# A graph network with expert layers on one core: the result gathered in an internal tensor and copied to the output at the end

## The diff under test

`keep_x2`, the adds and the spare rows go to a new internal DRAM tensor `x2_kept` of 3328 rows in the place of `out`. `out` gets 3125 rows instead of 3328. When all adds have landed, SyncE's queue copies rows 0 to 1663 and the last 5 rows from `x2_kept` to `out`, ScalarE's queue rows 1664 to 3119. Each copy is one DMA from DRAM to DRAM, seen as pieces of 13 whole rows (39936 B); each engine waits for its own. The host's slice of the result falls away; it is not in the device time.

```diff
--- before.py
+++ after.py
@@ -41,6 +41,7 @@
 TOP = 2
 PIECES = F // P + 2 * EX
 NS = (TOP * N + EX * (P - 1)) // P
+COPY = 13
 AHEAD_X = 4
 NO_NODE = -1.0
 SLOPE = 0.2
@@ -102,6 +103,7 @@
         edges = nc.dram_tensor("edges", (ET, 2 * P), I32, kind="Internal").ap()
         table = [nc.dram_tensor(f"table{l}", (NPAD, D + h), F32, kind="Internal").ap() for l, h in enumerate(HEADS)]
         normed = nc.dram_tensor("normed", (NPAD, D), F32, kind="Internal").ap()
+        x2_kept = nc.dram_tensor("x2_kept", (NPAD + P, D), F32, kind="Internal").ap()
         local = nc.dram_tensor("local", (V, P), BF16, kind="Internal").ap()
         mixed = [nc.dram_tensor(f"mixed{l}", (NPAD, D), F32, kind="Internal").ap() for l in range(3)]
 
@@ -209,6 +211,7 @@
         s_up = sem("s_up"); s_gelu = sem("s_gelu"); s_hTp = sem("s_hTp"); s_hT = sem("s_hT"); s_down = sem("s_down")
         s_y = sem("s_y"); s_added = [sem("s_added0"), sem("s_added1")]
         s_spare = sem("s_spare"); s_gated = sem("s_gated"); s_gates_p = sem("s_gates_p"); s_gates = sem("s_gates")
+        s_out_sp = sem("s_out_sp"); s_out_act = sem("s_out_act")
         s_dve = sem("s_dve"); s_acts = sem("s_acts"); s_pool = sem("s_pool"); s_den = sem("s_den"); s_tick_act = sem("s_tick_act"); s_tick_dve = sem("s_tick_dve")
 
         flat_PS = PS[:, :, :].rearrange("p b n -> p (b n)")
@@ -363,6 +366,15 @@
         def erm_flat(l):
             return erm[:, :, :].rearrange("p b h -> p (b h)")[:, 0:NB * 2 * HEADS[l]]
 
+        def out_rows(a, z):
+
+            at = slice(a * 16 * COPY, min(z * 16, N // COPY) * COPY)
+            return out[at, :].rearrange("(a r) d -> a (r d)", r=COPY)
+
+        def kept_rows(a, z):
+            at = slice(a * 16 * COPY, min(z * 16, N // COPY) * COPY)
+            return x2_kept[at, :].rearrange("(a r) d -> a (r d)", r=COPY)
+
         block = ctx.enter_context(nc.Block())
 
 
@@ -377,7 +389,7 @@
             sp.dma_start(edges[ET - 1:ET, 0:NE - full], src[full:NE].rearrange("(t e) -> t e", t=1)).then_inc(s_pad, 16)
             sp.dma_start(edges[ET - 1:ET, P:P + NE - full], dst[full:NE].rearrange("(t e) -> t e", t=1)).then_inc(s_pad, 16)
             sp.wait_ge(s_const, 3)
-            sp.dma_start(out[NPAD:NPAD + P, :], x[0:P, :]).then_inc(s_spare, 16)
+            sp.dma_start(x2_kept[NPAD:NPAD + P, :], x[0:P, :]).then_inc(s_spare, 16)
             pad = P - (NE - full)
             sp.dma_start(edges[ET - 1:ET, NE - full:P], src_k[0:1, 0:pad]).then_inc(s_pad, 16)
             sp.dma_start(edges[ET - 1:ET, P + NE - full:2 * P], src_k[0:1, P:P + pad]).then_inc(s_pad, 16)
@@ -442,6 +454,10 @@
 
             for q in range(2):
                 sp.wait_ge(s_added[q], 16 * (NS // 2))
+            sp.dma_start(out_rows(0, 8), kept_rows(0, 8)).then_inc(s_out_sp, 16)
+            sp.dma_start(out[N // COPY * COPY:N, :], x2_kept[N // COPY * COPY:N, :]).then_inc(s_out_sp, 16)
+            sp.wait_ge(s_out_sp, 32)
+
 
         @block.gpsimd
         def _(pool):
@@ -502,7 +518,7 @@
                 if n:
                     pool.wait_ge(s_added[(n + 1) % 2], 16 * ((n + 1) // 2))
                 pool.sem_inc(s_tick)
-                nc.gpsimd.indirect_dma_start(out[:, :], bass.IndirectOffsetOnAxis(
+                nc.gpsimd.indirect_dma_start(x2_kept[:, :], bass.IndirectOffsetOnAxis(
                     target_of[:, n:n + 1].bitcast(U32), 0), zr(n % 2, D), None, compute_op=ALU.add).then_inc(s_added[n % 2], 16)
 
             for l in range(3):
@@ -701,7 +717,7 @@
 
             def keep_x2(b):
                 act.wait_ge(s_rows, b.n + (NB * 3 + 1))
-                act.dma_start(out[bass.ds(b.row0(), P), :], x2(b.q)).then_inc(s_kept_x2[b.q], 16)
+                act.dma_start(x2_kept[bass.ds(b.row0(), P), :], x2(b.q)).then_inc(s_kept_x2[b.q], 16)
 
             sweep_nodes(act, [(lambda b: std(b, 3), 2), (xt, 1), (keep_x2, 1), (copy_weights, 0)])
             act.wait_ge(s_d, 1)
@@ -720,6 +736,11 @@
                 nc.scalar.activation(xT(b.q), flat_banks(0)[:, 0:D], ACT.Copy).then_inc(s_xgT, 1)
 
             sweep_nodes(act, [(gelu, 0), (copy_xT, 1)], count=NS)
+            for q in range(2):
+                act.wait_ge(s_kept_x2[q], 16 * (NB // 2 + 1 - q))
+                act.wait_ge(s_added[q], 16 * (NS // 2))
+            act.dma_start(out_rows(8, 15), kept_rows(8, 15)).then_inc(s_out_act, 16)
+            act.wait_ge(s_out_act, 16)
 
 
         @block.tensor
@@ -1462,9 +1483,9 @@
         a = _np.ascontiguousarray(inputs[name])
         arrays[f"in_{name}"] = a
         args[name] = nc.dram_tensor(f"in_{name}", a.shape, mybir.dt.from_np(a.dtype), kind="ExternalInput").ap()
-    out = nc.dram_tensor("out_0", (NPAD + P, D), F32, kind="ExternalOutput").ap()
+    out = nc.dram_tensor("out_0", (N, D), F32, kind="ExternalOutput").ap()
     gnn = [{n: args[f"L0_gnn_{n}{i}"] for n in ("W", "al", "ar", "b")} for i in range(3)]
     ffn = {n: args[f"L0_ffn_{n}"] for n in ("Wr", "Wi", "bi", "Wo", "bo")}
     gnn_ffn(nc, args["x"], args["src"], args["dst"], gnn, ffn, out)
     r = _run(nc, [arrays], core_ids=[0])
-    return r.results[0]["out_0"][0:N]
+    return r.results[0]["out_0"]
```

## The program it belongs to

```python
x = x + _L0_gnn_ref(_layernorm(x, axis=-1), W0, al0, ar0, b0, W1, ..., src, dst)   # three graph attention layers
x = x + _L0_ffn_ref(_layernorm(x, axis=-1)[None], Wr, Wi, bi, Wo, bo)[0]           # 8 experts, top 2 for each row
return x

# in _L0_ffn_ref, for each row of xf:
router_logits = jnp.einsum('th,eh->te', xf, Wr)
topk_vals, topk_idx = jax.lax.top_k(router_logits, TOP_K)
routing_weights = jax.nn.softmax(topk_vals, axis=-1)
h = jax.nn.gelu(jnp.einsum('th,efh->etf', xf, Wi) + bi[:, None, :], approximate=False)
expert_out = jnp.einsum('etf,ehf->eth', h, Wo) + bo[:, None, :]
...
out = jnp.einsum('tk,tkh->th', routing_weights, gathered)
```

## Where the time went without the edit

| quantity | value |
|---|---|
| time, median of 3 runs | 3498.02 us (3493.82 to 3498.36) |
| time of the profiled execution | 3498.02 us |
| span of the profiled execution | 3496.4 us |
| PE, PEld busy | 2860.5 us (82%), 1982.8 us (57%) |
| DVE busy | 2171.1 us (62%) |
| ACT busy | 1262.1 us (36%) |
| POOL busy | 1486.5 us (43%) |
| DMA, whole span | 765.99 MB, mean 219 GB/s |
| HBM read, written | 663.85 MB, 101.88 MB |

### Profiler output for the unedited kernel

The page is one execution under the profiler, slowest core; times in us unless marked ns, Lnnn a source line. Parts: engine busy times, 40 slices in busy tenths (PEclk is TensorE's granted clock), DMA queues, the critical chain, the costliest instruction groups (busy, mean ns, idle before and its releaser), DMA issues.

```text
span 3496.4 us, 59075 instructions
## 1 busy us (share of the span) xinstructions
PE 2860.5 (82%) x14522; PEld 1982.8 (57%) x14526; DVE 2171.1 (62%) x4157; ACT 1262.1 (36%) x2606; POOL 1486.5 (43%) x1494
## 2 busy tenths in 40 slices
PE   0796999998979798999887988889888544389997
PEld 0684555555568555555555865555555444377674
DVE  8646888888877588888887754555554444412121
ACT  0222555555544355555554432322222211101111
POOL 1003666666600266666660026666666100014343
PEclk9997999999989899999998989999999655569998
DMA  3234988899835588998984458888988566226665
GB/s 109 99 111 151 296 293 299 293 295 300 283 121 161 183 281 295 294 298 292 293 289 136 149 169 286 294 297 290 289 296 285 201 223 221 85 48 121 126 118 94
DMA packets 214249, 765.99 MB, mean 219 GB/s; under 512 B 33686, under 2 KB 73007, under 8 KB 214158
## 3 DMA queue, kind: packets, MB, share of 16 engines
q0 software_dynamic: 121520, 585.03, 53.0%
q1 hardware_dynamic: 75022, 131.25, 12.6%
q10 hardware_dynamic: 17632, 48.79, 3.6%
HBM read 663.85 MB, written 101.88 MB: 219 GB/s over the span
## 4 chain that ended last, share of the span: by engine, by line
PE 36%; DVE 22%; issue 20%; DMA 11%; ACT 4%; another core or an unknown queue 3%; ACTq 1%; POOL 1%; DVEq 1%; SPq 1%; POOLq 0%
PE PS L843 24%; DMA out<-arena,target_of 6%; PE PS L773 4%; DVE arena L1224 3%; DMA arena<-table 3%; PE PS L775 2%; PE PS L818 2%; DVE parts L1241 2%; DMA arena<-table,src_k 1%; DVE arena L1112 1%; DVE arena L1128 1%; DVE arena L1127 1%; PE PS L761 1%; DVE arena L1137 1%
## 5 line engine op out<-in xcount | busy, mean ns | idle before, releaser
L517 POOL DMA_INDIRECT arena<-table,src_k x945 | 962.2, 1018 | 510.1 <-PE PS L843 238.6
L843 PE MATMUL PS<-arena,S 128*128 128x384 f32 (+1 forms) x1848 | 701.5, 510 | 62.2 <-issue 49.9
L1224 DVE TENSOR_TENSOR arena<-arena,PS 128x768 f32<-128x768 f32 x630 | 586.5, 948 | 0.9 <-issue 0.9
L843 PEld LDWEIGHTS PS<-arena,S 128*128 128x128 f32 x1848 | 337.2, 192 | 275.9 <-issue 131.8
L517 POOL DMA_INDIRECT W<-table,src_k x315 | 316.8, 1006 | 165.6 <-PE PS L843 78.5
L773 PE MATMUL PS<-W_split,S 128*128 128x512 f32 x900 | 355.1, 412 | 31.7 <-DVE xT_rest L1151 30.8
L843 PE MATMUL PS<-parts,S 128*128 128x384 f32 (+2 forms) x1344 | 341.2, 376 | 42.9 <-issue 33.0
L843 PE MATMUL PS<-arena,S_weighted 128*128 128x384 f32 (+1 forms) x840 | 320.1, 512 | 51.5 <-issue 42.4
L818 PEld LDWEIGHTS PS<-erp,ST_b 128*128 128x128 bf16 x3780 | 197.6, 97 | 240.8 <-issue 172.9
L483 POOL DMA_DIRECT2D table<-arena x75 | 40.9, 545 | 660.1 <-ACT arena L579 648.4
L667 ACT ACTIVATE apart<-iota_row,dst_k 128x128 f32<-128x128 f32 x840 | 266.8, 392 | 91.8 <-issue 68.8
(11 more groups left out here) (248 smaller groups left out, 4707.1 us busy)
## 6 DMA issues: line engine op xcount, KB each, us to landing
local_b<-local SPq DMA_DIRECT2D x252, 160.0 KB
mixed<-sums ACTq DMA_DIRECT2D x75, 384.0 KB
arena<-mixed SPq DMA_DIRECT2D x75, 384.0 KB, 3.7
arena<-table SPq DMA_DIRECT2D x75, 384.0 KB, 5.1
table<-arena POOLq DMA_DIRECT2D x50, 390.0 KB, 3.6
arena<-in_x SPq DMA_DIRECT2D x48, 384.0 KB, 4.0
arena<-table,src_k POOLq DMA_INDIRECT x945
table<-arena POOLq DMA_DIRECT2D x25, 384.5 KB, 4.8
```

The lines of the kernel that those rows point to most:

```text
L517: nc.gpsimd.indirect_dma_start(edge_row(l, k % U)[:, 0:D + HEADS[l]], None, table[l][:, :], bass.IndirectOffsetOnAxis(src_k[:, k:k + 1].bi ...
L843: o = nc.tensor.matmul(flat[:, bass.ds(odd * 1024 + 512 * c, n)], onehot, row[:, c * HALF:c * HALF + n], start=False, stop=True, skip_grou ...
L1224: nc.vector.tensor_tensor(z, z, a, ALU.mult).then_inc(s_msg, 1)
```

## Forecast, written ahead of the run

PE was taken to hold the pace until the last sets, then a serial chain of adds into DRAM, with the copy behind it: 3498 + 34 (data) + 3 (issue and landing) = 3535 us, range 3521 to 3556 us.

## On the chip

Run time went up by 0.79%.

| | before | after |
|---|---|---|
| time, median | 3495.98 us (3493.82 to 3498.36) | 3523.08 us (3518.81 to 3529.8) |
| profiled execution: time, span | 3498.02 us, 3496.4 us | 3531.71 us, 3530.1 us |
| issue of the last add, then to the end of the span | 3485.8 us, 10.6 us | 3492.6 us, 37.5 us |
| bytes moved by DMA | 765.99 MB | 775.59 MB |

The change costs 27.1 us: the ratio is 1.0079, 95% interval 1.0061 to 1.0097, which is some 21 to 34 us. Both columns hold four runs; the profiled execution after, 3531.71 us, is a fifth one and longer than the four. Of the profiled execution's own 33.7 us of span, 26.9 us lie behind the issue of the last add. The other 6.8 us lie ahead of it, where the change copies nothing; the experiments take that up.

A forecast was written before the change was run, and what follows sets the result against it.

The forecast's parts named there:

- all of the copy lies on the path, and nothing before it changes: Kernel's end: the copy starts only when the last add has landed, nothing hides it; everything up to that add stays unchanged.
- 34 us of data: Copy after the last add: 9.6 MB, between 24 us at 403 GB/s and 48 us, taken as about 34 us.
- 3 us of issue and landing: Copy after the last add: its own DMA's issue and landing add some 3 us, judged by an add's 5.6 us.
- both sides of the copy share a bound near 403 GB/s, 48 us: Final copy: HBM is read and written, so 19.2 MB under one bound take 48 us; no chance given.
- two queues do not halve it: Final copy: both queues are served by the same 16 engines, so splitting the 9.6 MB does not halve its time.
- quicker adds into an internal tensor: The 56 adds: 1 us off each would give 3479 us; called very unlikely, faster by over 0.2% given 2%.

## Afterwards

### Why the prediction was right, and which of its terms were too large

The main cause: the change puts a DRAM-to-DRAM copy of 9.6 MB behind the last add, where nothing else is left to run. It takes 31.6 us from the first issue to the last landing. 26.9 us of that are paid in the tail of the profiled execution, and the measured change of the median is 27.1 us; the rest of the copy runs beside a drain of GpSimd at the end of the program (the DRAIN with which the engine closes its part) that was there before. With all but 5 rows of the copy taken out, the kernel was as fast as the old one (3499.87 us against 3501.36 us, both with the same register operations added ahead of some waits, which by themselves cost 11.4 us); with the large copies done twice, the part from the last add's issue to the end grew by another 31.8 us. That 26.9 and 27.1 us agree to 0.2 us is closer than the times can show, as the 95% interval of the change is some 21 to 34 us.

**The prediction: all of the copy lies on the path, and nothing before it changes.** The place was right. The copies were issued at 3498.1 us, when the last add had landed, and the last landed 0.4 us before the end. But not all of it was paid, as the old program did not end with the last add's landing (see below). The adds wait as long for their DMA as before: 5.36 us against 5.36 us for the one before the last. That the adds, stores and spare rows go to an internal tensor moved nothing that shows: with these but only 5 rows copied, ten runs had a median 1.5 us under nine of the old kernel.

**The prediction: slower, by 34 us of data and 3 us of issue and landing.** The way was right and the size too large: 37 us forecast, 27.1 us measured, and both terms that were off erred to the same side. The forecast time of 3535 us started from 3498 us, the median of three runs; with a fourth it is 3495.98 us, which takes 2 us more off the sum.

- The copy's own length was put at 37 us and measured 31.6 us. The 34 us were a choice between two rates, taken from a stretch of the gather stage at 286 GB/s, without a reason why a copy should go at that rate. In that stretch the DMA engines were 88% busy; an estimate for fully busy engines from the same row is 286 / 0.88 = 325 GB/s, which gives 29.5 us. The copy ran at 314 GB/s in its steady stretch, and a copy of only 15 KB showed what issue and landing take together: 2.0 us and not 3. Without those 2.0 us, 9.6 MB in 29.6 us are 324 GB/s. That the estimate fits is shown for this copy alone: loads of the same bytes into SBUF went at 272 GB/s.
- The end of the old program was taken to be the landing of its last add, and the description of the kernel says the same. It wasn't. SyncE saw that landing at 3491.6 us; the program went on until GpSimd's drain, 10.6 us long, ended at 3496.2 us. So the first 4.6 us behind the last landing were free. The run with only 5 rows copied shows it: that copy landed at 3495.2 us, the drain lasted until 3497.8 us, and from the last add's issue to the end it was 9.9 us, against 10.4 us without any copy. Against the old tail of 10.6 us the new one is 37.5 us, the add's issue and landing up to the copies' issue (5.5 us) and 32.0 us to the end: 26.9 us more.

The 5.4 us of the first and the 4.6 us of the second together are the 10 us between forecast and measured change.

**The rival: both sides of the copy share a bound near 403 GB/s, 48 us.** Rightly left out of the sum, as the 31.6 us show. The prediction said that the transfers behind the 403 GB/s touch DRAM on one side only. That is not so for all of them: in that stretch (8 to 12 us) SyncE's queue moved 0.24 of the 1.61 MB, by DMAs that both read and write DRAM (the edge lists and the spare rows). A run in which the same bytes went from DRAM into SBUF, with DRAM on one side only, was no faster but slower, 39.4 us at 272 GB/s. What sets the rates of the two is open: the DMA engines are shown 95 to 103% busy in both, at 314 and 272 GB/s. Smaller pieces were not tried.

**The prediction: two queues do not halve it, as the same 16 engines serve both.** Right: in a single run with all copies on SyncE's queue they took 31.8 us, with two queues 31.6 us. The Trainium skill, "DMA: Bandwidth & Descriptors", section "Issuing engines are not separate DMA queues", states the same, that DMAs started by different engines run on the same 16 DMA engines; this run agrees.

**The other side: quicker adds into an internal tensor.** They were not quicker, see above.

The profiled execution after is 33.7 us longer than that before, not 27. The rest, 6.8 us, lies ahead of the last add and is no effect of the change that the runs bear out: the medians differ by 27.1 us, the tail's 26.9 us and not 33.7, and a second pair of the two kernels, both with the added register operations, differed by 26.3 us in the medians and 26.8 us in the tails. The ten runs with only 5 rows copied, which have the internal tensor too, were not slower than the old kernel either. About 3 us of it are there when the tokens' stage starts (its first gather is issued at 3089.6 us before and at 3092.5 us after); from there to the first add it is 38.6 us before and 44.2 us after, but 38.5 and 38.6 us in the second pair. This start of the tokens' stage is shown below, first in the kernel before, then in the kernel after. Columns: stretch, us, busy us of PE, PEld, DVE, ACT and POOL with the number of instructions, granted clock, DMA share, GB/s.

```profile
3090.00:3130.00 40.00, 36.55 (x173) 33.13 (x174) 2.96 (x8) 4.94 (x8) 6.11 (x6) 0.66 0.17 50
```

```profile
3090.00:3130.00 40.00, 36.75 (x152) 34.03 (x152) 2.40 (x10) 3.57 (x5) 4.87 (x5) 0.50 0.17 50
```

In the same 40 us the granted clock averages 0.66 in one and stays at 0.50, the lower level of 1.2 GHz, in the other, and PE issues 173 against 152 matmuls. Why the clock rose earlier in one execution is not shown.

### What to carry to other kernels

Before work is added behind the last instruction, look at what the program waits for after it: the drains at the line that closes the blocks say how much of the tail is already taken, and that much of the new work is free, 4.6 us here. The rest is paid in full: a second copy behind the first cost 31.8 us more. A second queue does not shorten a copy once the DMA engines are busy (31.6 us with two, 31.8 us with one). It follows, though no run tried it, that a copy of the whole result should be moved while other engines work.

### What the runs showed of the hardware that I had not expected

- GpSimd's drain at the end of the program takes 9.9 to 10.6 us in all eight traces, counted from just before its last indirect DMA is issued, and that DMA has landed some 5 to 6 us into it. SyncE's takes 7 ns, VectorE's 1.0 to 1.1 us.
- A DMA of 15 KB from DRAM to DRAM took 2.0 us from issue to landing with no other DMA in flight. In the changed kernel the same DMA, issued behind a 5 MB copy on the same queue, landed 31.0 us after its issue. The Trainium skill, "DMA: Bandwidth & Descriptors", section "Anatomy of one DMA", gives about 2.0 us as the fixed part of a DMA issued by GpSimd; this one was issued by SyncE and took as long.
- 9.6 MB in pieces of 39936 B went from DRAM to DRAM in 31.4 us and, in one run, from DRAM into SBUF in 39.4 us (ScalarE's part in both, the last of the large DMAs to land), with the DMA engines 95 and 103% busy.
- Masking a register ahead of four kinds of wait, a change that leaves every value as it was, cost 11.4 us (3501.36 us against 3489.94 us; ratio 1.0034, 95% interval 1.0024 to 1.0045). Which wait pays for it was not tried.
